# One ring of seven PSUM banks for scores, row maxima and projections in a fused attention and feed-forward kernel

## The chip, the cores and the metric

The kernel runs on one core of one Trainium2 chip. The metric is device time in microseconds (us) of one execution, and the number that stands for a kernel is the median of its runs. Engines are named as in the profile: PE is the matrix engine (PEld its weight loads, which overlap the matmuls), DVE the vector engine, ACT the scalar engine, POOL the general engine, SP the engine whose queue issues all the DMAs.

## What is computed

A block of a transformer on x of shape (4, 1024, 256) in float32: causal attention with 16 heads of width 16, then a feed-forward part with a Hadamard transform in it; each part has a layer norm ahead of it and a layer norm on its result, and adds to x.

```python
x = x + layernorm(attention(layernorm(x), Wq, Wk, Wv, Wo, bo))      # softmax(q k^T / 4, causal) v, then @ Wo.T + bo
up = silu(x' @ W1.T) * (x' @ W3.T)                                    # x' = layernorm(x), 1024 hidden columns
x = x + layernorm(fwht(up) @ W2.T)                                    # fwht: Walsh-Hadamard over the 1024 columns
```

## The kernel before

All of it is one hand-ordered program per engine; engines meet by semaphores alone. Each engine executes its list strictly in order, so a wait holds everything behind it.

**Units.** Attention works on 16 units t (4 batches times 4 groups of 4 heads). The other stages work on 16 tiles of 256 rows. `each_body` (L143) lists 22 bodies, t = -1 to 20. Body t does the attention of unit t (`second`), the row maxima of unit t + 1 (`maxima`), layer norm and q, k, v projections of tile t + 5 (`front`), output projection and layer norm of tile t - 4 (`wo_stage`), and feed-forward of tile t - 5 (`ffn_stage`), each where it exists. Bodies 0 to 3 have no output projection and no feed-forward; body 4 has the output projection alone of these two; bodies 5 to 10 have everything; 11 to 14 lack the front; 15 also lacks the maxima; 16 to 20 have only the last two stages.

**Steps and places.** A body with attention has 12 steps s (512 query columns against one block of 128 keys; steps 0 to 3 are the first query half, 4 to 11 the second) and two places in each, so 24 places. I write (s, place), or place number k = 2 s + place. At a place PE issues, in this order: the scores of two heads (`scores`, L573: two matmuls side by side in the row groups of the array, up to 512 columns); one piece of the maxima of the next unit (`max_piece`, L552: two matmuls, and on the diagonal two small mask matmuls, L570); what the plan puts there; and at place 1 the product of the probabilities of the step before with V (`pv`, L585, four matmuls side by side in the column groups). ACT turns the scores into probabilities (`exps`, L741); POOL zeroes the upper triangle on diagonal steps; DVE takes the row maximum of each half of a maxima piece (`reduce_piece`, L880), 552 ns on average.

**Uses.** The plan tables FULL, LATE, EARLY and TAIL (L72 to L99) say at which place each projection stands. Such a thing is called a use: "lnT" and "ln2T" (transposes of normalised rows), "qk" 0 and 1, "v", "attn" (output projection), "maxT" (the maxima transposed to rows), "ffn" 0 to 7 (gate and linear columns of one of 8 hidden chunks), and "down" (the last projection, 48 matmuls in two halves, at (8, 0) and (9, 1)). In FULL, ffn 0 to 7 stand at (0,0), (0,1), (1,1), (2,0), (3,0), (4,0), (6,0), (7,0), lnT at (2,1), ln2T at (10,0). `x_part` (L491) issues a use on PE; the `x_reader` of ACT (L688) and that of DVE (L856) read its result. An ffn use is read by ACT (tanh of the gate, L722) right after it, and by DVE (L874, then L877) one place later, behind that place's reductions; then ACT copies the high part and POOL computes the low part (L1013) of the hidden chunk. L877's semaphore is `f_h`, that of the low part `f_lo`; `c_lo` tells that DVE has read ln2T, `a_lo` that it has read lnT, `m_red` counts the reductions, `exp_done` the exps.

**PSUM.** There are 8 banks of 512 float32 columns. `Sp` has 2 banks for scores, `Vp` 1 for the product with V, `Xp` 2 for the uses, `Mp` 3 for the maxima. Scores wait for the exps of the place before:

```python
pe.wait_ge(exp_done, after(exp_done, 2 * NS * t + 2 * s + p))          # L578, each place
pe.wait_ge(m_red, after(m_red, 2 * NM * t + n - MB + 1))               # L559, each half n of a maxima piece
```

A half of a maxima piece thus waits for the reduction three halves back; a use waits for the reader of the use two before it (`x_read`, L483). In bodies 16 to 20 the uses have all five banks of `Xp` and `Mp`.

**The loop through memory.** At the end of body t - 1 the attention result is copied out of PSUM (`copy_o`), stored to DRAM, and from there body t loads the softmax denominators (`load_denominators`, L356). DVE inverts them in `reciprocals` (L847), which in FULL stands at (2, 0), behind that place's reductions and ahead of its reading of ffn 2. The reciprocals go through DRAM once more and come back for `normalise_o` (L851) at (3, 1).

## Time and profile before

| what | value |
|---|---|
| median of 3 runs | 1152.42 us (1145.0 to 1163.54) |
| the profiled execution | 1142.66 us |
| its span, first to last instruction | 1140.9 us |
| mean granted PE clock | 0.911 of full |
| start of bodies 0, 5, 11, 15 | 106.8, 343.0, 718.5, 954.8 us |
| length of a body: 1 / 7 / 13 / 15 | 43.4 / 61.6 / 58.5 / 52.3 us |
| after the last attention, bodies 16 to 20 | 133.9 us |

Times in the trace count from the span's start. A row of the timeline gives start, duration, engine, line, operation and tiles, and in brackets how long the engine sat idle before it and what ended that. PE's records overlap, so a busy share of PE above 80% does not say that it is at its limit; the start of the next instruction says more.

### The profile page before, as it was taken

Reading aid. Unit: us, or ns where it says so; the run is one execution under the profiler, and the core shown is the slowest. Engines: PE = TensorE matmul, PEld = TensorE weight load, DVE = VectorE, ACT = ScalarE, POOL = GpSimd, SP = SyncE. Lnnn points to the kernel's source line nnn. Section 1 sums busy time; section 2 is a strip of 40 time slices with the busy share of each in tenths; the row PEclk is TensorE's granted clock in tenths of the full one; section 3 lists DMA queues with packets and bytes.
Section 4 is the critical chain, followed back from the end, with each engine's and each line's share of the span. In section 5 each row is a group of like instructions: output and inputs, shape, how many; then the busy total and the mean of one; then the engine's idle time right before and its main releaser. Section 6 shows DMA issues by size and latency. Waiting matters only on the chain.

```text
span 1140.9 us, 18845 instructions
## 1 busy us (share of the span) xinstructions
PE 944.9 (83%) x6928; PEld 634.7 (56%) x6928; DVE 681.7 (60%) x1719; ACT 530.2 (46%) x909; POOL 311.0 (27%) x526
## 2 busy tenths in 40 slices
PE   3759888888787979899898989798889898868886
PEld 2635434434345656566666566565555555558876
DVE  6327466566475667667666766576657574235653
ACT  2202455555353645464454545364546454533433
POOL 0052031121212232323223232232323323223433
PEclk9856889889698999999899999898989898988998
DMA  4523512312222222131312222211111111111110
GB/s 126 186 101 116 159 61 93 126 57 99 78 91 81 90 77 102 50 118 58 118 41 75 82 95 82 78 38 67 48 67 49 61 53 49 37 48 39 39 39 19
DMA packets 75597, 88.20 MB, mean 77 GB/s; under 512 B 9073, under 2 KB 57842, under 8 KB 75506
## 3 DMA queue, kind: packets, MB, share of 16 engines
q1 hardware_dynamic: 75506, 87.00, 22.3%
q8 instruction: 55, 0.90, 0.3%
q14 instruction: 36, 0.29, 0.1%
HBM read 48.45 MB, written 38.01 MB: 76 GB/s over the span
## 4 chain that ended last, share of the span: by engine, by line
PE 48%; DMA 16%; ACT 11%; SPq 9%; DVE 9%; issue 5%; POOL 1%; POOLq 0%; ACTq 0%; DVEq 0%
PE XMp L478 16%; PE Sp L581 9%; ACT Pt L746 8%; PE Vp L598 8%; DMA o_scratch<-On 7%; PE XMp L546 6%; PE XMp L560 5%; SPq L340 5%; DVE m L887 2%; DMA r_scratch<-dr 2%; PE XMp L570 2%; SPq L348 2%; DMA oT_hi<-r_scratch 2%; ACT work L737 1%; DVE work L877 1%
## 5 line engine op out<-in xcount | busy, mean ns | idle before, releaser
L887 DVE TENSOR_REDUCE m<-XMp 128x1 f32<-128x512 f32 (+3 forms) x768 | 388.4, 552 | 287.1 <-PE XMp L570 190.3
L746 ACT ACTIVATE Pt<-Sp 128x1024 f32<-128x1024 f32 (+3 forms) x384 | 309.9, 807 | 178.9 <-PE Sp L581 177.7
L581 PE MATMUL Sp<-Qs,Ks 50*128 50x512 f32 (+3 forms) x768 | 178.9, 462 | 72.4 <-ACT Pt L746 68.8
L581 PEld LDWEIGHTS Sp<-Qs,Ks 50*128 50x128 f32 x768 | 75.6, 193 | 233.5 <-ACT Pt L746 166.5
L560 PE MATMUL XMp<-Ks,Qs 48*128 48x512 f32 (+3 forms) x768 | 171.1, 381 | 30.7 <-DVE m L887 16.5
L598 PE MATMUL Vp<-Pt,Vg 128*32 128x512 f32 (+3 forms) x1536 | 178.9, 527 | 1.2 <-POOL Pt L1006 1.2
L478 PE MATMUL XMp<-nT_hi,w_hi 128*128 128x256 f32 x512 | 118.5, 315 | 40.0 <-DVE work L877 33.8
L1003 POOL TENSOR_TENSOR spare_p<-spare_p 1x1 f32<-1x1 f32 x128 | 24.3, 190 | 419.7 <-ACT Pt L746 419.7
L1013 POOL TENSOR_TENSOR hh_lo<-work,hh_hi 128x256 fp32r<-128x256 f32 x128 | 94.7, 740 | 120.1 <-ACT hh_hi L686 120.0
L560 PEld LDWEIGHTS XMp<-Ks,Qs 48*128 48x128 f32 x768 | 94.4, 204 | 49.1 <-DVE m L887 31.0
L478 PEld LDWEIGHTS XMp<-nT_hi,w_hi 128*128 128x128 f32 x512 | 85.4, 208 | 45.8 <-DVE work L877 36.5
L478 PE MATMUL XMp<-nT_lo,w_hi 128*128 128x256 f32 x512 | 109.3, 298 | 0.0
L478 PE MATMUL XMp<-nT_hi,w_lo 128*128 128x256 f32 x512 | 108.7, 296 | 0.0
L722 ACT ACTIVATE work<-XMp 128x256 f32<-128x256 f32 x128 | 48.4, 379 | 100.0 <-PE XMp L478 99.5
L686 ACT ACTIVATE hh_hi<-work 128x256 fp32r<-128x256 f32 x128 | 53.0, 414 | 78.5 <-DVE work L877 77.8
L990 POOL TENSOR_TENSOR rs<-ve,mhalf 128x2 f32<-128x2 f32 x64 | 44.5, 695 | 155.3 <-DVE ve L823 154.9
L478 PEld LDWEIGHTS XMp<-nT_lo,w_hi 128*128 128x128 f32 x512 | 86.4, 208 | 0.0
L478 PEld LDWEIGHTS XMp<-nT_hi,w_lo 128*128 128x128 f32 x512 | 86.1, 207 | 0.0
L1006 POOL TENSOR_SCALAR_AFFINE_SELECT Pt<-Pt 128x512 f32<-128x512 f32 x128 | 80.0, 625 | 0.0
L546 PE MATMUL XMp<-w_hi,hh_hi 128*128 128x256 f32 x256 | 73.8, 288 | 5.2 <-POOL hh_lo L1013 5.2
L570 PE MATMUL XMp<-maskB,identB 128*128 128x128 bf16 x512 | 78.0, 238 | 0.0
L874 DVE SCALAR_TENSOR_TENSOR hw<-work,XMp 128x256 f32<-128x256 f32 x128 | 52.4, 410 | 38.1 <-ACT work L722 36.9
(100 smaller groups left out, 1264.9 us busy)
## 6 DMA issues: line engine op xcount, KB each, us to landing
Qs<-qk_scratch SPq DMA_DIRECT2D x136, 96.0 KB
Ks<-qk_scratch SPq DMA_DIRECT2D x136, 96.0 KB
qk_scratch<-qk_hi SPq DMA_DIRECT2D x16, 512.0 KB, 2.8
qk_scratch<-qk_lo SPq DMA_DIRECT2D x32, 256.0 KB, 3.2
qk_scratch<-qk_hi SPq DMA_DIRECT2D x32, 256.0 KB, 3.2
o_scratch<-On SPq DMA_DIRECT2D x32, 256.0 KB, 4.9
work<-in_x SPq DMA_DIRECT2D x21, 256.0 KB, 3.0
work<-o_scratch SPq DMA_DIRECT2D x32, 128.0 KB
```

What stands on the lines that cost most here:

```text
L340: sp.dma_start(dst[par][64 * half:64 * half + 48, p, n * CH:(n + 1) * CH].bitcast(F32), qk_dram[(t // 4) % B, kind + g // 2, :, rows, n * ...
L478: mm = nc.tensor.matmul(dst, left[lh][:, k, lcols], right[rh][:, k, rcols], start=(n == 0), stop=stop and n == 3 * k_chunks - 1)
L546: mm = nc.tensor.matmul(half, hh[lh][:, k, i * P:(i + 1) * P], w2[rh][:, k, :], start=(k == 0 and n == 0), stop=(k == NF - 1 and n == 2))
L560: mm = nc.tensor.matmul(Mp[:, n % MB, 0:w], Qs[par][lo:lo + 48, p, i * P:(i + 1) * P], Ks[par][lo:lo + 48, p, k0:k0 + w], start=True, stop ...
L570: nc.tensor.matmul(Mp[:, (2 * k + half) % MB, w - P:w], identB[:], maskB[:], start=False, stop=True).then_inc(m_full, 1)
L581: mm = nc.tensor.matmul(Sp[:, half, 0:n], Ks[par][lo:lo + 50, p, kb * P:(kb + 1) * P], Qs[par][lo:lo + 50, p, q0:q0 + n], start=True, stop ...
L598: mm = nc.tensor.matmul(Vp[32 * h:32 * h + 32, CH - n:CH], Vg[par][:, kb, h, :], Pt[:, s % 2, h, 0:n], start=(kb == 0), stop=(kb == 4 * c ...
L686: return nc.scalar.activation(dst, src, ACT.Copy, **kw)
L746: nc.scalar.activation(Pt[:, s % 2, 2 * p:2 * p + 2, 0:n], Sp[:, :, 0:n], ACT.Exp, scale=SCALE).then_inc(exp_done, 1)
L887: nc.vector.tensor_reduce(dst, Mp[:, n % MB, 0:w], AX.X, ALU.max, negate=True).then_inc(m_red, 1)
L1006: nc.gpsimd.affine_select(out=v, in_=v, compare_op=ALU.is_ge, fill=0.0, base=0, pattern=[[0, HG], [1, P]], channel_multiplier=-1).then_inc ...
L1013: nc.gpsimd.tensor_tensor(hh[1][:, j, :], hf[:, j % 2, :], hh[0][:, j, :].bitcast(F32), ALU.subtract)\
```

## The change

`Sp`, `Xp` and `Mp` are gone. One tensor `Rp` of seven banks serves all of scores, maxima and uses. `ring_of_banks` walks the whole program in PE's order when the kernel is built. Scores, a maxima piece (both halves together) and the Hadamard products take two neighbouring banks, any other use takes one. Each takes the bank, or neighbouring pair, whose latest holder was handed out longest ago, and PE waits, ahead of its first matmul, for the readers of the former holders of its banks (`wait_for_banks`). The waits at the start of a body are dropped. "down" becomes two uses of one bank each, read by two ACT copies of 256 columns in place of one of 512; the order of PE is otherwise the same. ACT's tanh gains a wait for DVE's reading of the tanh two before it.

```diff
+RING = 7
-     (8, 0): ("down", 0), (10, 0): ("ln2T", 0), (11, 0): ("v", 0)},
-    {("down", 0): (9, 1), ("v", 0): (11, 1)},
+     (8, 0): ("down", 0), (9, 1): ("down", 1), (10, 0): ("ln2T", 0), (11, 0): ("v", 0)},
+    {("v", 0): (11, 1)},
...
+    banks, former, last = {}, {}, {b: (-1, None) for b in range(RING)}
+    for n, (use, count) in enumerate(order):
+
+        chosen = min((range(b, b + count) for b in range(RING + 1 - count)),
+                     key=lambda group: (max(last[b][0] for b in group), sum(last[b][0] for b in group)))
+        banks[use] = list(chosen)
+        former[use] = [u for i, u in enumerate(last[b][1] for b in chosen) if u and u not in [last[b][1] for b in chosen[:i]]]
+        last.update({b: (n, use) for b in chosen})
...
-        Sp = ctx.enter_context(nc.psum_tensor("Sp", [P, 2, 512], F32))
-        XMp = ctx.enter_context(nc.psum_tensor("XMp", [P, 2 + MB, 512], F32))
+        Rp = ctx.enter_context(nc.psum_tensor("Rp", [P, RING, 512], F32))
...
+            def read(kind, j, n):
+
+                return {"lnT": (a_lo, n + 1), "qk": (a_qklo, 2 * n + j + 1), "v": (a_vout, n + 1), "had": (had_out, j + 1),
+                        "maxT": (m_row, 2 * n + j + 1), "attn": (c_raw, n + 1), "ln2T": (c_lo, n + 1),
+                        "ffn": (f_h, 8 * n + j + 1), "down": (f_raw, 2 * n + j + 1),
+                        "score": (exp_done, 2 * NS * n + j + 1), "max": (m_red, 2 * NM * n + 2 * j + 2)}[kind]
+
+            def wait_for_banks(*use):
+                for before in FORMER[use]:
+                    s, n = read(*before)
+                    pe.wait_ge(s, after(s, n))
...
+                wait_for_banks("max", k, t)
                 for half in range(2):
-                    lo, n = 64 * half, 2 * k + half
-                    if not (isinstance(t, int) and t == 0 and n < MB):
-                        pe.wait_ge(m_red, after(m_red, 2 * NM * t + n - MB + 1))
...
-                pe.wait_ge(exp_done, after(exp_done, 2 * NS * t + 2 * s + p))
+                wait_for_banks("score", 2 * s + p, t)
...
-                    if j >= 2 and not maxima:
+                    if j >= 2:
                         act.wait_ge(f_w, 8 * f + j - 1)
```

What moves is the waits. On PE in body 1, at places (7, 0) and (7, 1) (`Sp` or `Rp<-Qs,Ks` are scores, `XMp` or `Rp<-Ks,Qs` maxima, `Vp` the product with V), before:

```order
L581 MATMUL Sp<-Qs,Ks 128x512 [waits exp_done]
L581 MATMUL Sp<-Qs,Ks 128x512
L560 MATMUL XMp<-Ks,Qs 128x128 [waits m_red,stacked0_K11,stacked0_Q11]
L560 MATMUL XMp<-Ks,Qs 128x128 [waits m_red]
L570 MATMUL XMp<-maskB,identB 128x128 x2
L581 MATMUL Sp<-Qs,Ks 128x512 [waits exp_done]
L581 MATMUL Sp<-Qs,Ks 128x512
L560 MATMUL XMp<-Ks,Qs 128x512 [waits m_red] x2
L598 MATMUL Vp<-Pt,Vg 32x512 [waits exp_done]
L598 MATMUL Vp<-Pt,Vg 32x512 x3
```

and with the change:

```order
L624 MATMUL Rp<-Qs,Ks 128x512 [waits exp_done,m_red]
L624 MATMUL Rp<-Qs,Ks 128x512
L603 MATMUL Rp<-Ks,Qs 128x128 [waits exp_done,stacked0_K11,stacked0_Q11]
L603 MATMUL Rp<-Ks,Qs 128x128
L613 MATMUL Rp<-maskB,identB 128x128 x2
L624 MATMUL Rp<-Qs,Ks 128x512 [waits m_red]
L624 MATMUL Rp<-Qs,Ks 128x512
L603 MATMUL Rp<-Ks,Qs 128x512 [waits exp_done,m_red]
L603 MATMUL Rp<-Ks,Qs 128x512
L641 MATMUL Vp<-Pt,Vg 32x512 [waits exp_done]
```

The wait for the exps of the place before has moved from the scores to the maxima piece behind them; the scores now wait for reductions of two places back.

On PE in body 7, at (7, 0) to (8, 0), the second stretch: before, with ffn 7 (`XMp<-nT_..`) between:

```order
L581 MATMUL Sp<-Qs,Ks 128x512 [waits exp_done]
L581 MATMUL Sp<-Qs,Ks 128x512
L560 MATMUL XMp<-Ks,Qs 128x128 [waits m_red,stacked0_K11,stacked0_Q11]
L560 MATMUL XMp<-Ks,Qs 128x128 [waits m_red]
L570 MATMUL XMp<-maskB,identB 128x128 x2
L478 MATMUL XMp<-nT_hi,w_hi 128x256 [waits m_row]
...
L581 MATMUL Sp<-Qs,Ks 128x512 [waits exp_done]
L581 MATMUL Sp<-Qs,Ks 128x512
L560 MATMUL XMp<-Ks,Qs 128x256 [waits m_red] x2
```

and with the change:

```order
L624 MATMUL Rp<-Qs,Ks 128x512 [waits m_red,f_h]
L624 MATMUL Rp<-Qs,Ks 128x512
L603 MATMUL Rp<-Ks,Qs 128x128 [waits exp_done,stacked0_K11,stacked0_Q11]
L603 MATMUL Rp<-Ks,Qs 128x128
L613 MATMUL Rp<-maskB,identB 128x128 x2
L512 MATMUL Rp<-nT_hi,w_hi 128x256 [waits m_red]
...
L624 MATMUL Rp<-Qs,Ks 128x512 [waits m_red]
L624 MATMUL Rp<-Qs,Ks 128x512
L603 MATMUL Rp<-Ks,Qs 128x256 [waits f_h,exp_done]
L603 MATMUL Rp<-Ks,Qs 128x256
```

The scores of place (7, 0) now wait for `f_h`, DVE's reading of ffn 6 of two places back, and the maxima piece of (8, 0) for that of ffn 7.

On PE in body 7, at (2, 0) and (2, 1): before, ffn 3 waits for `f_h` of ffn 2 and the scores behind it for exps alone:

```order
L560 MATMUL XMp<-Ks,Qs 128x128 [waits m_red]
L570 MATMUL XMp<-maskB,identB 128x128 x2
L478 MATMUL XMp<-nT_hi,w_hi 128x256 [waits f_h]
...
L478 MATMUL XMp<-nT_hi,w_lo 128x256 x2
L581 MATMUL Sp<-Qs,Ks 128x256 [waits exp_done]
```

and with the change:

```order
L603 MATMUL Rp<-Ks,Qs 128x128
L613 MATMUL Rp<-maskB,identB 128x128 x2
L512 MATMUL Rp<-nT_hi,w_hi 128x256 [waits exp_done]
...
L512 MATMUL Rp<-nT_hi,w_lo 128x256 x2
L624 MATMUL Rp<-Qs,Ks 128x256 [waits m_row,f_h]
```

The wait for ffn 2 has moved behind ffn 3, to the scores of (2, 1).

## Rows read from the trace of the kernel before

**Rows 1.** The page's busy time of each engine.

```profile
PE 944.9 (83%) x6928; PEld 634.7 (56%) x6928; DVE 681.7 (60%) x1719; ACT 530.2 (46%) x909; POOL 311.0 (27%) x526
```

**Rows 2.** By stretch: length, busy PE, PEld, DVE, ACT, POOL; PE clock, DMA share, GB/s.

```profile
156.50:199.90 43.40, 36.23 (x274) 17.53 (x270) 28.49 (x65) 23.97 (x33) 9.67 (x19) 0.92 0.26 92
...
469.80:531.40 61.60, 54.52 (x438) 37.47 (x434) 41.61 (x106) 31.81 (x56) 17.83 (x31) 0.97 0.24 83
...
837.10:895.60 58.50, 51.72 (x396) 34.08 (x392) 37.94 (x94) 29.98 (x52) 17.42 (x30) 0.93 0.16 55
...
954.80:1007.10 52.30, 44.58 (x302) 29.03 (x302) 13.64 (x43) 29.53 (x51) 15.14 (x27) 0.91 0.13 45
```

**Rows 3.** PE's waits in body 7 (469.8 to 531.4): total, times, longest.

```profile
PE XMp L478 <- DVE work L877: 3.7, 2, 3.1
PE Sp L581 <- ACT Pt L746: 2.5, 5, 0.7
PE XMp L560 <- DVE m L887: 0.9, 1, 0.9
```

**Rows 4.** The same for body 1, body 13 and body 15.

```profile
PE Sp L581 <- ACT Pt L746: 6.7, 11, 0.9
...
PE Sp L581 <- ACT Pt L746: 3.5, 7, 0.8
...
PE Sp L581 <- ACT Pt L746: 7.4, 8, 2.3
```

**Rows 5.** Timeline of body 1, places (6, 1) to (7, 1), steps without a use.

```profile
181.18 0.51 PE L581 MATMUL Sp<-Qs,Ks 50*128 50x512 f32 x2
...
181.73 1.02 ACT L746 ACTIVATE Pt<-Sp 128x1024 f32<-128x1024 f32 x1 [0.69 <-PE Sp L581]
...
182.81 0.50 PE L581 MATMUL Sp<-Qs,Ks 50*128 50x512 f32 x2 [0.66 <-ACT Pt L746]
...
183.15 0.40 PE L560 MATMUL XMp<-Ks,Qs 48*128 48x512 f32 x2
```

**Rows 6.** Timeline of DVE in body -1, from 70 to 107 us.

```profile
74.51 1.02 DVE L887 TENSOR_REDUCE m<-XMp 128x1 f32<-128x384 f32 x2 [0.66 <-PE XMp L570]
...
102.28 4.88 DVE L887 TENSOR_REDUCE m<-XMp 128x1 f32<-128x512 f32 x8 [0.64 <-PE XMp L570]
```

**Rows 7.** Timeline of body 7, places (2, 0) and (2, 1).

```profile
482.33 0.35 DVE L849 RECIPROCAL dr<-dn 128x32 f32<-128x32 f32 x1 [1.27 <-DMA dn<-o_scratch]
...
483.00 0.42 DVE L877 TENSOR_TENSOR work<-hw,XMp 128x256 f32<-128x256 f32 x1
...
483.48 0.80 PE L478 MATMUL XMp<-nT_hi,w_hi 128*128 128x256 f32 x2 [3.07 <-DVE work L877]
...
486.34 0.46 PE L581 MATMUL Sp<-Qs,Ks 50*128 50x256 f32 x2
```

**Rows 8.** Timeline of body 7, places (7, 0) to (8, 0).

```profile
507.52 0.50 PE L581 MATMUL Sp<-Qs,Ks 50*128 50x512 f32 x2
...
508.35 0.42 DVE L877 TENSOR_TENSOR work<-hw,XMp 128x256 f32<-128x256 f32 x1
...
512.61 0.42 DVE L877 TENSOR_TENSOR work<-hw,XMp 128x256 f32<-128x256 f32 x1
512.69 0.28 PE L560 MATMUL XMp<-Ks,Qs 48*128 48x256 f32 x2
```

**Rows 9.** Timeline of body 7, places (5, 0) and (10, 0) to (11, 0).

```profile
498.81 0.42 DVE L877 TENSOR_TENSOR work<-hw,XMp 128x256 f32<-128x256 f32 x1
498.87 0.50 PE L581 MATMUL Sp<-Qs,Ks 50*128 50x512 f32 x2
...
524.36 2.48 DVE L887 TENSOR_REDUCE m<-XMp 128x1 f32<-128x512 f32 x4 [3.02 <-PE XMp L560]
...
525.07 0.52 PE L560 MATMUL XMp<-Ks,Qs 48*128 48x512 f32 x2
...
526.31 0.33 PE L581 MATMUL Sp<-Qs,Ks 50*128 50x128 f32 x2
...
526.76 0.68 DVE L810 TENSOR_TENSOR nT_lo<-XMp,nT_hi 128x512 fp32r<-128x512 f32 x1
```

More of the change, by code:

```diff
@@ L41 @@
 LEAD = 16
-MB = 3
+RING = 7
 STEPS = [(c, kb) for c in range(S // CH) for kb in range(4 * c + 4)]
@@ L84 @@
      (3, 1): ("ffn", 4), (4, 1): ("ffn", 5), (5, 0): ("attn", 0), (5, 2): ("maxT", 0), (6, 0): ("ffn", 6),
-     (7, 0): ("ffn", 7), (8, 0): ("down", 0), (10, 0): ("ln2T", 0)},
-    {("down", 0): (9, 1)}, FULL.places, FULL.lo_before, FULL.lo_after)
+     (7, 0): ("ffn", 7), (8, 0): ("down", 0), (9, 1): ("down", 1), (10, 0): ("ln2T", 0)},
+    {}, FULL.places, FULL.lo_before, FULL.lo_after)
 EARLY = Plan(
@@ L113, in uses_of, with tile_of @@
     uses = plan_of(second, maxima, front, wo_stage or ffn_stage).uses
-    order = [uses[k] for k in sorted(uses)]
-    return {u: n for n, u in enumerate(u for u in order if has.get(u, has.get(u[0])))}
-def ring(maxima):
-    return 2 if maxima else 2 + MB
+    return {u: at for at, u in uses.items() if has.get(u, has.get(u[0]))}
+def tile_of(kind, j, t):
+    return {"lnT": t + 5, "qk": t + 5, "v": t + 5, "maxT": t + 1 - j, "attn": t - 4, "ln2T": t - 4, "ffn": t - 5, "down": t - 5}[kind]
 def diagonal(s):
@@ L156, in each_body, with ring_of_banks, body @@
     body(20, 0, False, False, False, False, True)
+def ring_of_banks():
+    order = [((kind, j, a), 1) for a in range(4) for kind, j in FRONT_USES] + [(("had", n, 0), 2) for n in range(2)]
+    def body(t, par, second, maxima, front, wo_stage, ffn_stage):
+        uses = uses_of(second, maxima, front, wo_stage, ffn_stage)
+        for s in range(NS):
+            for place in range(2):
+                if second:
+                    order.append((("score", 2 * s + place, t), 2))
+                if maxima:
+                    order.append((("max", 2 * s + place, t + 1), 2))
+                for spot in (0,) if place == 0 else (1, 2):
+                    order.extend(((kind, j, tile_of(kind, j, t)), 1) for (kind, j), at in uses.items() if at == (s, spot))
+    each_body(body)
+    banks, former, last = {}, {}, {b: (-1, None) for b in range(RING)}
[5 more added lines that the diff above has]
+        last.update({b: (n, use) for b in chosen})
+    return banks, former
+BANKS, FORMER = ring_of_banks()
 def block(nc, x, wqT, wkT, wvT, woT, bo, w1T, w3T, w2T, had, ident, upper, out):
@@ L600, in pv @@
                 mm.then_inc(pv_done, 1)
[L602 to L614 removed]
             def body(t, par, second, maxima, front, wo_stage, ffn_stage):
[L617 to L620 removed]
+                uses, plan = uses_of(second, maxima, front, wo_stage, ffn_stage), plan_of(second, maxima, front, wo_stage)
                 def use_half(s, place, i):
[L623 to L629 removed]
+                    for (kind, j), at in uses.items():
+                        if (s, place) == (plan.halves.get((kind, j), at) if i else at):
+                            x_part(kind, j, i, tile_of(kind, j, t))
                 for s in range(NS):
@@ L754, in body @@
             def body(t, par, second, maxima, front, wo_stage, ffn_stage):
-                numbers, plan = uses_of(second, maxima, front, wo_stage, ffn_stage), plan_of(second, maxima, front, wo_stage)
+                uses, plan = uses_of(second, maxima, front, wo_stage, ffn_stage), plan_of(second, maxima, front, wo_stage)
                 for s in range(NS):
@@ L772, in body @@
                             u = plan.read.get((s, spot))
-                            if u in numbers:
-                                x_reader(*u, numbers[u] % ring(maxima), t + 5, t + 1, t - 4, t - 5, maxima=maxima)
+                            if u in uses:
+                                x_reader(*u, tile_of(*u, t))
                     if isinstance(t, int) and t == -1 and s == 8:
@@ L901, in body @@
             def body(t, par, second, maxima, front, wo_stage, ffn_stage):
-                numbers, plan = uses_of(second, maxima, front, wo_stage, ffn_stage), plan_of(second, maxima, front, wo_stage)
+                uses, plan = uses_of(second, maxima, front, wo_stage, ffn_stage), plan_of(second, maxima, front, wo_stage)
                 c, f = t - 4, t - 5
```

148 lines of the change are left out of this document (63 added, 85 removed).

## Prediction

> **What bounds the kernel now.** I read the page's busy shares first. PE is busy 83% of the span, DVE 60%, ACT 46% [rows 1], so PE's order is the spine and the question is where it stops. The table by stretch then shows that the program is made of stages with different slack. Body 1 has 36.2 us of PE in 43.4, body 7 has 54.5 in 61.6, body 13 51.7 in 58.5, body 15 44.6 in 52.3 [rows 2]. No stage leaves PE more than about 7 to 8 us of visible idle time per body. That is the most that removed waits can give back, and the waits of PE say whose it is. In body 1 it is nearly all scores waiting for exps, 6.7 us in 11 waits [rows 4]. In body 7 only 2.5 us are of that kind; 3.7 us are ffn uses waiting for DVE (L877), and 0.9 us is a maxima piece waiting for a reduction [rows 3]. The reader should see that the kernel has two different loops: PE and ACT in the early bodies, PE and DVE in the full ones.
>
> **The ring is not deep.** A place hands out 2 banks for scores, 2 for maxima and 17 times in 24 (FULL) one for a use, 4.7 on average, from 7. A holder therefore comes round after about one and a half places. I listed, for each thing in the program, the former holders of its banks. In bodies 0 to 3, 22 of 24 maxima pieces wait for the exps of the place before, and 21 of 24 scores for the reductions of two places back. In bodies 5 to 10, per body, 16 maxima pieces and 10 scores wait for exps of the place before, 9 maxima pieces for both reductions of the piece before, and 14 scores or maxima pieces for the reader of a use of two places back. The last kind is new. Before, a use waited for a use; nothing else did.
>
> **Term 1, the exp loop.** From one scores start to the next is 1.63 us where nothing else is in the way: 0.55 us to the exp's start, 1.02 us of exp, then 0.06 us [rows 5]. With the change the scores go ahead and the maxima piece waits instead. It stands 0.34 us behind the scores (182.81 to 183.15 [rows 5]). So each of these waits shrinks by one pair of matmuls, 0.34 us, and does not vanish: place (s, 1) still cannot do its maxima piece and its product with V before the exp of (s, 0) is done. Body 1 has 11 such waits, some shorter or with narrower matmuls; I take 2.2 us per body of the 6.7, so -9 us for bodies 0 to 3. Bounds: 0, and -27 if all waits go (4 times 6.7). Body 4, like them in its exps but with a memory loop of its own: -1.5, from -5 to +2.
>
> **Term 2, the fill.** In body -1 there are only maxima, and DVE is the limit. Between its reductions DVE idles again and again for 0.2 to 0.7 us until a masked piece is ready; the rows show the first and last of some ten such breaks with 0.66 and 0.64 us [rows 6], since three banks let PE run only one and a half pieces ahead. With pairs from seven banks PE is two pieces ahead and the breaks close: -4 us, from -6 to 0. The Hadamard products and the four front tiles: 0, since a 17 us wait of DVE for the first pieces, for data from memory, follows either way.
>
> **Term 3, the full bodies, 5 to 10.** (a) Before (2, 1). ffn 3 starts at 483.48, when DVE has read ffn 2, and DVE was held by the denominators from memory until 482.33 [rows 7]. That transfer counts from the end of the body before, so what is gained or lost ahead of it is absorbed, as long as it is under the 1.27 us that DVE sat idle. With the change ffn 3 is done in that hole and the scores of (2, 1) wait in its place; that wins the 1.4 us that 12 matmuls take (2.8 us as it is, because the clock had dropped: 483.48 to 486.34 [rows 7]). But the reciprocals take a second trip through memory and come back for `normalise_o` just as DVE is ready for it, so I count only 0.3 us of it as kept.
> (b) Behind (4, 0). Here I put each new wait against the trace: when does the reader end, when did the waiting instruction start before? The scores of (7, 0) started at 507.52, the reading of ffn 6 ends at 508.77 (508.35 + 0.42): with 0.07 us for the semaphore 1.3 us late [rows 8]. The maxima piece of (8, 0) started at 512.69, the reading of ffn 7 ends at 513.03: 0.4 us late for its first record and 0.65 for its weight load [rows 8]. The scores of (5, 0): 499.23 against 498.87, 0.4 us [rows 9]. The scores of (11, 0): 527.44 against 526.31, 1.2 us [rows 9]. The maxima piece of (10, 1), started at 525.07, waits for both reductions of (10, 0), the first half of the four that take 2.48 us from 524.36, so until 525.60: 0.6 us, 0.7 for its weight load [rows 9]. That of (6, 1) is a tenth or two late in the same way. That is some 4.3 us of new waits. Against them stand the exp waits behind (4, 0), three of 0.4 to 0.5 us, that shrink, and the 0.9 us of the last maxima piece [rows 3]. Going through (7, 0) to the next body by hand with the durations of these rows, where new waits also cover old ones, the stretch comes out 0.15 us shorter from the scores of (7, 0) on, after those scores have been put off by 1.3 us. Net: -0.3 + 0.4 + 0.15 + 1.35 - 0.15 = +1.45 us per body, +8.7 us for six. Bounds: -2 (all visible exp waits go, nothing new binds) and +4 (all 4.3 stay, 0.3 is won) per body, so -12 to +24.
>
> **Term 4, bodies 11 to 14.** The same uses with LATE's places; 3.5 us of exp waits [rows 4] and the same late readers, in other pairs. I take +1.5 per body, +6; bounds -4 to +12. **Term 5, body 15.** No maxima, so the scores have a ring of three pairs to themselves: their 7.4 us of waits [rows 4] can mostly go, but ACT itself waits for DVE and the memory loop; -4, from -7.4 to 0. **Term 6, the rest.** PE's waits there are for other data than banks; the two copies of "down" (an ACT operation on 1024 columns takes 1.02 us [rows 5], so one on 512 some 0.5 as an estimate, and of it now overlaps the second half's matmuls) win -0.5, from -3 to +1. The extra copy costs ACT some 0.2 us per body, beside 30 us of idle ACT in each [rows 2]. The new wait of tanh is for a reading two uses back, long done.
>
> **Sum.** -9 - 1.5 - 4 + 8.7 + 6 - 4 - 0.5 = -4.3 us on the profiled execution of 1142.7, so 1138.4. The median of the three runs is 9.8 us above that execution; on that scale it is 1148.
>
> **The clock.** Body 1 ran at 0.92, body 7 at 0.97 [rows 2]; the low level, 1.2 of 2.4 GHz, came in body 7 behind the 3.07 us wait of ffn 3, whose matmuls then took twice their time [rows 7]. The change cuts that wait in pieces of 1 to 2 us. If the drop stays away, up to 1.5 us per body is won, mostly absorbed by the second trip through memory. I put nothing for it.
> The Trainium skill, "TensorE: Matmul & The Clock Gate", section "A second HAM failure mode: psum-queue depth-cycling", speaks against such a ring: a kernel that cycled through PSUM banks left PE short idles between groups of matmuls, and its clock went up and down. Here the trace has drops where PE has its many short waits (body 1, 0.92) and fewer in the full bodies, so it half agrees.
> The Trainium skill, "Perfetto Trace Analysis", section "Optimizing Tensor Performance", says that independent groups should rotate through banks so that the reading of one overlaps the matmuls of the next. By this rule alone the exp waits would go. The rows above show only a third of them going, as a maxima piece behind the scores still waits.
>
> **Rivals.**
> A, faster: the run-ahead frees more than one pair of matmuls. For it: in body 1 DVE and ACT are busy only 28.5 and 24.0 of 43.4 us, so neither would be the limit. Against it: the list of former holders. All exp waits of bodies 0 to 3 go (-27), body 15 gives 7, the fill 4, bodies 5 to 14 come out even: -38 on 1152, 1115 us; at half of it 1133.
> B, slower: from scores that wait for DVE's reading of a use. The place is (5, 0), (7, 0), (8, 0), (10, 1) and (11, 0) in ten bodies; the price 4.3 us per body of new waits; it decides if PE does not win it back, that is if the old waits of ACT stay as they are while the new ones come on top. Bodies 5 to 10 at +4, 11 to 14 at +3, the early ones at -2 in all: +34, 1186 us; at two thirds 1175.
> C, slower by the clock, the mechanism of short waits: if bodies 5 to 14 fell from 0.95 to body 1's 0.92 and a little below, some 5% of PE's 54 us in ten bodies, +27 and the sum's -4: 1175 us.
> D, nothing happens: new waits are met anyway, old ones come back elsewhere, 1152 us. It is inside the forecast.
>
> **How the numbers follow.** A measurement of this kernel can tell about 2% (23 us) from no change. Forecast with D: 0.62; A: 0.24, most of it near its half; B: 0.10; C: 0.04. The forecast is 1148 us. Terms 1 and 3 carry the width: 1117 to 1178 leaves out the far halves of A, B and C. Faster by over 2% 0.24, within 2% 0.62, slower by over 2% 0.14.
>
> **What would show it.** In the profile after, exps' share of PE's waits should be at the maxima pieces, not at the scores, and in body 1 be about two thirds of before; body 1 should be near 41 us. In body 7 the scores should show waits for L877's successor of 1 to 1.5 us at (7, 0) and for nT_lo at (11, 0), and the body should be 62 to 64 us long, with no 3 us wait at (2, 0). DVE in body -1 should run without breaks. It is wrong if body 1 shrinks by more than 5 us (A), if body 7 grows beyond 65 (B), or if the clock of bodies 5 to 10 falls below 0.93 (C).

## The result and the profile after

The changed kernel takes 1176.95 us (median of 4 runs, 1169.73 to 1179.39), the kernel before 1154.12 in the runs beside it (1145.0 to 1163.54): a ratio of 1.0214, 95% interval 1.0131 to 1.0297. It is slower by some 24 us. I had forecast 1148 with a range up to 1178 and most of the chance on no visible change. The ratios, here and below, leave out the executions of a kernel that fell in a slower state, so a ratio can differ a little from that of the medians beside it. The profiled execution of the changed kernel has a span of 1168.0 us against 1140.9, and a mean granted PE clock of 0.897 against 0.911. It lies 7 us below the median of its kernel and that of before 11 us below its own, so the tables by body, which compare these two, add up to 27 us.

The busy times of the page hardly moved: DVE has 6 us less, ACT 3 more, and PE's 12 more are the same 6928 matmuls at a lower clock [rows 1].

```profile
PE 956.9 (82%) x6928; PEld 642.7 (55%) x6928; DVE 675.4 (58%) x1719; ACT 532.8 (46%) x925; POOL 310.2 (27%) x526
```

So the time has to be looked for by stretch. These are the lengths in the two profiled executions, body by body from the start of one to that of the next, beside what I had predicted:

| stretch | before | after | difference | predicted |
|---|---|---|---|---|
| load to the first maxima | 71.1 | 68.7 | -2.4 | 0 |
| body -1 (fill) | 35.7 | 29.1 | -6.5 | -4 |
| bodies 0 to 3 | 181.5 | 172.1 | -9.4 | -9 |
| body 4 | 54.7 | 57.6 | +2.9 | -1.5 |
| bodies 5 to 10 | 375.5 | 406.4 | +30.9 | +8.7 |
| bodies 11 to 14 | 236.2 | 251.4 | +15.2 | +6 |
| body 15 | 52.3 | 48.2 | -4.1 | -4 |
| bodies 16 to 20 | 133.9 | 134.4 | +0.5 | -0.5 |

The early bodies and the end came out near the forecast, the start better than it, the full bodies did not. The windows of bodies 1, 8, 13 and 15 show it (columns as in [rows 2]):

```profile
148.90:189.39 40.49, 36.63 (x273) 17.79 (x270) 28.04 (x65) 23.47 (x33) 9.67 (x19) 0.92 0.28 99
...
529.50:598.54 69.04, 59.69 (x437) 41.17 (x433) 41.79 (x106) 32.68 (x57) 17.77 (x31) 0.90 0.21 74
...
863.09:923.13 60.04, 51.72 (x396) 33.48 (x392) 37.82 (x96) 30.35 (x53) 17.10 (x30) 0.95 0.16 55
...
985.37:1033.60 48.23, 42.16 (x298) 28.54 (x294) 13.61 (x42) 29.02 (x52) 15.04 (x26) 0.89 0.15 51
```

Body 8 of the kernel before, to stand beside the second line:

```profile
531.40:594.60 63.20, 55.56 (x438) 37.83 (x434) 41.76 (x106) 31.94 (x56) 17.81 (x31) 0.95 0.24 81
```

DVE has the same work to 0.03 us and ACT 0.7 us more, yet the body is 5.8 us longer and the clock 0.90. PE's own busy time is 4.1 us more for the same matmuls. Over bodies 5 to 10 together, before and after:

```profile
343.05:718.55 375.50, 328.94 (x2597) 225.08 (x2594) 249.57 (x636) 190.45 (x334) 105.65 (x185) 0.96 0.24 81
```

```profile
327.54:733.93 406.39, 350.61 (x2598) 238.50 (x2594) 246.47 (x636) 194.45 (x340) 105.37 (x185) 0.92 0.22 75
```

Of the 30.9 us, 21.7 are busy time of PE on the same matmuls and 9.2 are idle time. PE's waits in body 8 of the changed kernel say on what (total, times, longest):

```profile
PE Rp L512 <- DVE work L895: 2.7, 1, 2.7
PE Rp L603 <- DVE work L895: 2.7, 3, 1.7
PE Rp L624 <- DVE work L895: 1.6, 2, 1.2
PE Rp L624 <- DVE nT_lo L827: 1.3, 1, 1.3
PE Rp L603 <- DVE m L905: 0.5, 1, 0.5
PE Rp L624 <- DVE xT_lo L827: 0.2, 1, 0.2
```

L603 is maxima, L624 scores, L512 a use. No wait for an exp is left; before, bodies 7 [rows 3] and 8 have five each, 2.5 us. In their place scores and maxima wait for DVE's reading of a use (L895, L827), 5.8 us in all, where before only a use did. In body 1, where no ffn use stands, the waits for exps have moved to the maxima pieces and shrunk from 6.7 us to 2.1:

```profile
PE Rp L603 <- ACT Pt L763: 2.1, 6, 0.5
PE Rp L512 <- DVE xT_lo L827: 1.0, 1, 1.0
...
```

And in body -1 DVE runs 25 reductions in one stretch where before there was a break after every two to eight [rows 6]:

```profile
85.12 13.17 DVE L905 TENSOR_REDUCE m<-Rp 128x1 f32<-128x384 f32 x25 [0.71 <-PE Rp L613]
```

### The profile page after: what moved, and what is told of

Read it like the earlier page. It is cut to its first block, busy times and chain, and to the rows that moved or that the text cites. A ratio compares the mean times of both kernels' runs of the same rounds, so it can differ in the third digit from the quotient of the medians.

```text
span 1168.0 us, 19252 instructions
## 1 busy us (share of the span) xinstructions
PE 956.9 (82%) x6928; PEld 642.7 (55%) x6928; DVE 675.4 (58%) x1719; ACT 532.8 (46%) x925; POOL 310.2 (27%) x526
## 3 DMA queue, kind: packets, MB, share of 16 engines
q1 hardware_dynamic: 75506, 87.00, 21.9%
## 4 chain that ended last, share of the span: by engine, by line
PE 48%; DMA 15%; DVE 15%; SPq 9%; issue 7%; ACT 5%; POOL 2%; POOLq 0%; DVEq 0%; ACTq 0%
PE Rp L512 17%; PE Vp L641 7%; PE Rp L624 7%; PE Rp L603 6%; DVE m L905 6%; DMA o_scratch<-On 6%; PE Rp L589 5%; ACT Pt L763 3%; SPq L374 3%; DMA r_scratch<-dr 3%; PE Rp L613 2%; SPq L382 2%; DVE work L895 2%; DMA oT_hi<-r_scratch 2%; DVE hw L892 2%
## 5 line engine op out<-in xcount | busy, mean ns | idle before, releaser
L905 DVE TENSOR_REDUCE m<-Rp 128x1 f32<-128x512 f32 (+3 forms) x768 | 387.6, 551 | 322.3 <-PE Rp L613 223.0
L763 ACT ACTIVATE Pt<-Rp 128x1024 f32<-128x1024 f32 (+3 forms) x384 | 307.0, 807 | 163.4 <-PE Rp L624 159.2
L603 PE MATMUL Rp<-Ks,Qs 48*128 48x512 f32 (+3 forms) x768 | 159.2, 409 | 73.3 <-DVE work L895 27.7
L624 PE MATMUL Rp<-Qs,Ks 50*128 50x512 f32 (+3 forms) x768 | 177.3, 460 | 49.0 <-DVE work L895 28.8
L624 PEld LDWEIGHTS Rp<-Qs,Ks 50*128 50x128 f32 x768 | 76.1, 194 | 203.7 <-DVE m L905 72.9
L512 PE MATMUL Rp<-nT_hi,w_hi 128*128 128x256 f32 x512 | 120.4, 320 | 26.0 <-DVE work L895 19.7
L603 PEld LDWEIGHTS Rp<-Ks,Qs 48*128 48x128 f32 x768 | 81.6, 203 | 107.1 <-issue 40.1
L512 PE MATMUL Rp<-nT_hi,w_lo 128*128 128x256 f32 x512 | 111.8, 303 | 0.0
L512 PE MATMUL Rp<-nT_lo,w_hi 128*128 128x256 f32 x512 | 111.8, 303 | 0.0
L512 PEld LDWEIGHTS Rp<-nT_hi,w_hi 128*128 128x128 f32 x512 | 87.7, 213 | 31.7 <-DVE work L895 22.1
L512 PEld LDWEIGHTS Rp<-nT_hi,w_lo 128*128 128x128 f32 x512 | 89.2, 215 | 0.0
L512 PEld LDWEIGHTS Rp<-nT_lo,w_hi 128*128 128x128 f32 x512 | 88.6, 213 | 0.0
```

Of the source, the lines that this page charges most:

```text
L512: mm = nc.tensor.matmul(dst, left[lh][:, k, lcols], right[rh][:, k, rcols], start=(n == 0), stop=stop and n == 3 * k_chunks - 1)
L603: mm = nc.tensor.matmul(pair("max", k, t)[:, half, 0:w], Qs[par][lo:lo + 48, p, i * P:(i + 1) * P], Ks[par][lo:lo + 48, p, k0:k0 + w], sta ...
L624: mm = nc.tensor.matmul(pair("score", 2 * s + p, t)[:, half, 0:n], Ks[par][lo:lo + 50, p, kb * P:(kb + 1) * P], Qs[par][lo:lo + 50, p, q0: ...
L763: nc.scalar.activation(Pt[:, s % 2, 2 * p:2 * p + 2, 0:n], pair("score", 2 * s + p, t)[:, :, 0:n], ACT.Exp, scale=SCALE).then_inc(exp_done, 1)
L905: nc.vector.tensor_reduce(dst, pair("max", k, t)[:, half, 0:w], AX.X, ALU.max, negate=True).then_inc(m_red, 1)
```

## Where the full bodies lose it

I lined up the starts of the scores of each place in bodies 7 to 10, measured from the start of the body, and took after minus before, as a mean of the four. The lag is what the changed kernel is behind (+) or ahead (-) by then:

```
scores of place   (2,0)  (2,1)  (3,0)  (4,0)  (4,1)  (5,0)  (7,0)  (8,0)  (8,1)  (9,1)  (10,1)  (11,0)  end
lag, us           +2.8   -1.4   -2.0   -1.4   +2.0   +3.1   +4.4   +3.4   +4.5   +3.9   +4.3    +6.3    +6.1
```

Four places carry most of it. **(1, 1)**: the maxima piece waits 1.73 us for the reading of an ffn use, and the use behind it runs at the low clock. In body 8 of the changed kernel:

```profile
537.29 0.42 DVE L895 TENSOR_TENSOR work<-hw,Rp 128x256 f32<-128x256 f32 x1
...
537.76 0.49 PE L603 MATMUL Rp<-Ks,Qs 48*128 48x512 f32 x2 [1.73 <-DVE work L895]
...
538.28 0.78 PE L512 MATMUL Rp<-nT_hi,w_hi 128*128 128x256 f32 x2
```

The first pair of ffn 2 lasts 0.78 us; such a pair (that of ffn 5) at full clock lasts 0.50 in a run below. That loss is won back at (2, 1), as predicted: the 3 us wait of [rows 7] is gone. **(4, 1)**: at (4, 0) PE arrives 1.4 us ahead and meets the loop through memory:

```profile
552.28 0.50 PE L624 MATMUL Rp<-Qs,Ks 50*128 50x512 f32 x2
...
554.27 0.69 DVE L871 TENSOR_TENSOR work<-work,oT_hi 128x512 f32<-128x512 f32 x1 [2.71 <-DMA oT_hi<-r_scratch]
...
555.33 0.42 DVE L895 TENSOR_TENSOR work<-hw,Rp 128x256 f32<-128x256 f32 x1
...
555.81 0.80 PE L512 MATMUL Rp<-nT_hi,w_hi 128*128 128x256 f32 x2 [2.74 <-DVE work L895]
...
558.67 0.53 PE L624 MATMUL Rp<-Qs,Ks 50*128 50x512 f32 x2
```

DVE sits 2.71 us for the reciprocals from memory, `normalise_o` (L871) and the reading of the use before stand behind it, and ffn 5 waits 2.74 us. Then its twelve matmuls last from 555.81 to 558.67, 2.86 us, at the low level of the clock. A lead of 1.4 us has become a lag of 2.0. **(7, 0)** and **(11, 0)**: scores that wait for a use's reader. (At (11, 0) 0.5 us of waiting for a reduction, ahead of the maxima piece of (10, 1), comes on top.)

```profile
571.35 0.42 DVE L895 TENSOR_TENSOR work<-hw,Rp 128x256 f32<-128x256 f32 x1
...
571.82 0.50 PE L624 MATMUL Rp<-Qs,Ks 50*128 50x512 f32 x2 [1.21 <-DVE work L895]
...
591.60 0.68 DVE L827 TENSOR_TENSOR nT_lo<-Rp,nT_hi 128x512 fp32r<-128x512 f32 x1
...
592.43 0.33 PE L624 MATMUL Rp<-Qs,Ks 50*128 50x128 f32 x2 [1.26 <-DVE nT_lo L827]
```

Two theories came out of this. W: the new waits from (4, 1) on cost what they show. Q: the waits before (4, 0) delay the rows of the maxima and, behind them in SP's queue, the reciprocals, so that the loop through memory comes late. SP's queue in body 8 of the changed kernel:

```profile
540.28 0.59 SPq L396 DMA_DIRECT2D dn<-o_scratch  x1
542.09 2.68 SPq L382 DMA_DIRECT2D Qs<-mrow  x4
544.81 0.40 SPq L350 DMA_DIRECT2D xa<-in_x  x1
545.32 0.41 SPq L402 DMA_DIRECT2D work<-in_x  x1
545.77 1.30 SPq L405 DMA_DIRECT2D work<-o_scratch  x2
547.12 0.45 SPq L410 DMA_DIRECT2D r_scratch<-dr  x1
550.62 1.22 SPq L414 DMA_DIRECT2D oT_hi<-r_scratch  x2
```

The denominators (`dn`) are loaded at 540.28, and DVE has inverted them by 543.98 (543.64 + 0.34). The store of the reciprocals is issued only at 547.12, behind the maxima's rows, which waited 1.2 us for `mrow`, and four loads.

## The experiments

The runs beside each had the kernel before at 1144.4 to 1153.1 us, so I compare ratios; a difference to the changed kernel is one of ratios, times 1152.

**1 and 2. The new waits alone, on the kernel before.** Its banks stay as they are; PE gets the waits that the ring has added, on readers of uses. Early: those of (1, 0) and (1, 1) in bodies 5 to 14. Late: those from (4, 1) on. The ring's three at (2, 1), (3, 0) and (3, 1) are in neither set.

```diff
+EXTRA = {
...
+    ('score', 14, 5): [('ffn', 6, 0)],
+    ('max', 16, 6): [('ffn', 7, 0)],
+    ('score', 22, 5): [('ln2T', 0, 1)],
...
+            def extra_waits(*user):
+                for kind, j, n in EXTRA.get(user, ()):
+                    s, m = {"ffn": (f_h, 8 * n + j + 1), "ln2T": (c_lo, n + 1), "lnT": (a_lo, n + 1),
+                            "qk": (a_qklo, 2 * n + j + 1)}[kind]
+                    pe.wait_ge(s, after(s, m))
...
+                extra_waits("max", k, t)
...
+                extra_waits("score", 2 * s + p, t)
```

> The kernel before with its old banks, and PE waits added: in bodies 5 to 14, at places (1, 0) and (1, 1) only, the scores or the maxima piece wait for DVE's reading of ffn 0 or ffn 1, as in the changed kernel (20 waits). Nothing else is changed. Theory L (the loop): the maxT transposition stands behind this wait, so the copy of its rows comes 2 to 3 us later, SP's queue issues the loads of the memory loop late, and normalise_o and ffn 5 behind it; with a second stretch of low PE clock each body gets 1.5 to 3 us longer, +15 to +30 us in all. Rival R (what I predicted): everything ahead of (2, 1) is absorbed in the wait for the denominators, 0 to +3 us.

> The kernel before with its old banks, and PE waits added: in bodies 5 to 14, from place (4, 1) on, the scores or maxima piece wait for DVE's reading of a use (ffn, ln2T, qk, lnT) of two places back, where the changed kernel has that wait (45 waits in ten bodies). Theory W (new waits on readers): +3 to +4 us per body, +30 to +40 us. My predicted reckoning: 1.5 us per body, +15 us. Rival C (the clock or something else than these waits): under +8 us.

Early: 1157.96 us, 0.9962 (0.9909 to 1.0015): no loss that can be told from none, as rival R said; in the profile bodies 5 to 14 are 4.5 us longer. Late: 1189.14 us, 1.0315 (1.0255 to 1.0375), +36 us, so theory W holds. The profile puts less of it on the waits: bodies 5 to 14 are 27.5 us longer than before (20.7 in 5 to 10, 6.8 in 11 to 14), 0.6 us for each of the 45 waits. Another 12.8 us lie in bodies 0 to 3, which this run leaves as they were and which ran at a lower clock (the last section comes back to that). Step by step, in bodies 7 to 10, the late waits repeat the changed kernel: scores of (7, 0) +1.40 us where it has +1.38, (7, 1) -0.51 and -0.52, (8, 0) -0.50 and -0.50, (8, 1) +1.00 and +1.06. The waits of body 8 are those of the trace above, beside what is left of the old ones:

```profile
PE XMp L525 <- DVE work L932: 4.2, 2, 3.6
PE Sp L636 <- DVE work L932: 1.8, 2, 1.3
PE Sp L636 <- ACT Pt L801: 1.7, 3, 0.7
PE Sp L636 <- DVE nT_lo L865: 1.2, 1, 1.2
PE XMp L614 <- DVE work L932: 0.7, 1, 0.7
```

**3. Both sets.** Do they add up to more than each?

> The kernel before with both sets of added waits, the early ones of e_wait_early and the late ones of e_wait_late. If they add, 1153 + 36 + 0 = 1189 us. If the early ones cost only in company of late ones (by putting off the loop through memory), 1195 to 1203. If they come to less than 1189, the rest of the loss of the changed kernel comes from its run-ahead into the loop and the clock, not from the waits.

1183.08 us, 1.0316 (1.0249 to 1.0382): the same as the late ones alone. In the profile bodies 5 to 14 are 31.4 us longer, where 4.5 and 27.5 make 32.0. The two sets do not interact, in the old banks.

**4. The ring only outside bodies 4 to 14.** In these, scores keep two banks, uses two, maxima three, half by half, as before; the divided "down" and the wait of tanh stay.

```diff
+FIXED = range(4, 15)
...
+        if fixed:
+            groups = [(0, 1)] if count == 2 else [(2,), (3,)]
```

> The changed kernel, but in bodies 4 to 14 the seven banks are handed out as in the kernel before (two for scores, two in turn for uses, three in turn for the halves of the maxima, each half with a wait of its own); the ring is used in the start, bodies -1 to 3 and 15 to 20. The divided down and tanh's wait stay everywhere. If the loss lies in the banks of the full bodies: 1154 - 9 (start and body -1) - 9 (bodies 0 to 3) - 4 (body 15) = 1132 us, within 5. If it lies in the divided down or tanh's wait, the bodies 5 to 14 stay 3 us or more longer each and the time is 1160 or more.

1129.07 us, 0.981 (0.9753 to 0.9866): as expected, the ring is worth some 22 us (15 to 28) outside bodies 4 to 14. In the profile bodies 5 to 14 are as before to 0.1 us on average (single ones to 2.3), the time ahead of body 0 is 8.9 us shorter, bodies 0 to 3 are 1.6 shorter and what follows body 14 is 2.6 shorter. So the divided "down" and the wait of tanh cost nothing there, and the whole loss is how banks are handed out in the full bodies: which bank, and in pairs for the maxima.

**5. The ring, with a rest for slow banks.** A bank that ffn, lnT, qk or ln2T held is handed out as if it had been taken three hand-outs later.

```diff
-        last.update({b: (n, use) for b in chosen})
+        last.update({b: (n + (REST if use[0] in ("ffn", "lnT", "qk", "ln2T") else 0), use) for b in chosen})
```

> The changed kernel, but in the ring a bank whose holder is read by DVE late (ffn, lnT, qk, ln2T) counts as handed out three hand-outs later than it was, so it rests longer. Waits of scores or maxima for such a reader two places back fall from 10 to 0.7 per full body; waits of maxima for the reductions of the place before rise from 9 to 13. Theory W: bodies 5 to 14 lose most of their 46 us of extra time, 1135 to 1148 us. Rival P (pairs of maxima waiting for both reductions of the place before are what costs): no better than the changed kernel, 1170 or more. Rival C (clock drops from many short waits): in between, 1155 to 1170, with a PE clock in the full bodies that stays under 0.94.

1138.62 us, 0.9895 (0.9836 to 0.9955), 37 us below the changed kernel: theory W again, and rival P, for which the pairs of the maxima were what costs, is out. In body 8 the waits for use readers are down from 8.5 us to 0.3. But PE arrives at (4, 0) 4.3 us ahead and all of that is given back: the scores of (4, 1) stand for the exp, and that for the loop through memory (that exp stands, on ACT, behind a copy that needs DVE's reading of a use, and this behind `normalise_o`, for which DVE waits 3.37 us).

```profile
PE Rp L625 <- ACT Pt L764: 4.3, 3, 3.4
PE Rp L604 <- DVE m L906: 1.8, 1, 1.8
PE Rp L604 <- ACT Pt L764: 0.3, 1, 0.3
PE Rp L604 <- DVE work L896: 0.3, 1, 0.3
```

**6 to 9. SP's queue in another order.** The store of the reciprocals goes ahead of the maxima's rows, and these, now behind the four loads, ahead of the reload. Made on the changed kernel, on the kernel before, on the rest and on the ring outside.

```diff
-                if second:
+                if second and not wo_stage:
                     maxima_rows(t, par, 1)
...
                     load_o(t - 4, par)
+                    store_reciprocals(t - 4)
+                    maxima_rows(t, par, 1)
                     spread_reciprocals(t - 4)
```

> The changed kernel; in SP's queue, from body 4 on, the four copies of the second half's maxima rows (which wait for maxT 1) are issued behind the loads of the attention result and the store of the reciprocals, in place of ahead of them. Banks and PE are as in the changed kernel. Theory Q: in bodies 7 to 10 the maxT rows are ready 2 to 3 us later than before, hold SP's queue, and so put off the second trip of the reciprocals and ffn 5; with the new order normalise_o starts 2 us or more earlier, the 2.7 us wait of ffn 5 shrinks below 1 us, and bodies 5 to 14 get 2 to 3 us shorter each: 1147 to 1157 us. Rival: the second trip is not held by the queue but by the transfers or by DVE, 1172 to 1177.

> The kernel before with the same new order of SP's queue and nothing else. DVE there sat idle only 0.2 us for the reciprocals in half of the bodies, so earlier arrival helps little: 0 to -7 us (1146 to 1153). If it gains 15 us or more, the second trip was a limit of the kernel before too, and the loss of the changed kernel isn't told apart by it.

> The kernel of e_rest (late-read banks rest longer) with the new order of SP's queue. In e_rest the places ahead of (4, 0) ran 4.3 us ahead of the kernel before in each full body, and all of it was given back at (4, 0) to (5, 0). If the second trip of the reciprocals takes it back, 2 to 2.5 us per body come free here: 1112 to 1120 us. If something else does, 1133 or more.

> The kernel of e_hybrid (old banks in bodies 4 to 14, the ring elsewhere) with the new order of SP's queue. As for the kernel before, little: 1122 to 1130 us.

| kernel | us | ratio to before | interval |
|---|---|---|---|
| changed, new queue order | 1148.97 | 0.9987 | 0.9947 to 1.0027 |
| before, new queue order | 1141.86 | 0.9933 | 0.9887 to 0.9978 |
| rest, new queue order | 1100.81 | 0.9597 | 0.951 to 0.9684 |
| ring outside, new queue order | 1117.47 | 0.9735 | 0.9638 to 0.9832 |

The order of one queue, with no byte or matmul changed, is worth 26 us to the changed kernel, 8 to the kernel before, 9 to the ring outside and 34 to the rest, where I had expected 19 to 27. With the new order in both, the changed kernel is behind the kernel before by 6 us in place of 24. In the profiles of the changed kernel it gives back 17 us in bodies 5 to 10 and 7 in body 4, and nothing in 11 to 14. In bodies 7 to 10 it gives back 4.0 us each, and to the kernel before 0.04. In body 8 of the changed kernel with the new order the store follows the denominators by 3.2 us, where it took 6.8:

```profile
530.87 0.59 SPq L396 DMA_DIRECT2D dn<-o_scratch  x1
...
534.05 0.38 SPq L410 DMA_DIRECT2D r_scratch<-dr  x1
534.48 2.73 SPq L382 DMA_DIRECT2D Qs<-mrow  x4
537.56 1.28 SPq L416 DMA_DIRECT2D oT_hi<-r_scratch  x2
```

and at (4, 0) `normalise_o` has no wait, ffn 5 waits 0.66 us in place of 2.74, and its first pair runs 0.50 us in place of 0.80:

```profile
541.53 1.40 DVE L876 TENSOR_TENSOR work<-work,oT_hi 128x512 f32<-128x512 f32 x1
...
543.77 0.50 PE L517 MATMUL Rp<-nT_hi,w_hi 128*128 128x256 f32 x2 [0.66 <-DVE work L900]
```

**10 to 12. Which uses need the rest.** A rest for ffn 0 and 1 alone; for all others; and the second again with the new queue order.

```diff
-        last.update({b: (n, use) for b in chosen})
+        last.update({b: (n + (3 if use[0] == "ffn" and use[1] < 2 else 0), use) for b in chosen})
```

and for all others:

```diff
-        last.update({b: (n, use) for b in chosen})
+        last.update({b: (n + (3 if use[0] in ("lnT", "qk", "ln2T") or use[0] == "ffn" and use[1] > 1 else 0), use) for b in chosen})
```

> The changed kernel, with SP's queue as in it, where only the banks of ffn 0 and ffn 1 rest three hand-outs longer. The waits for ffn 0 and 1 at (1, 0) and (1, 1) are gone; those from (2, 1) on stay, if in part at other places. If the early waits were what made the loop late: the maxT rows come at 9 to 10 us from a body's start, normalise_o 1 us earlier, no second clock drop at (4, 0): 1177 - 20 = 1150 to 1163 us. If the early waits cost nothing (as in e_wait_early): 1170 or more.

> The changed kernel where the banks of ffn 2 to 7, lnT, qk and ln2T rest longer, and those of ffn 0 and 1 don't. The waits at (1, 0) and (1, 1) stay, all later ones but two are gone. Late waits cost 2.5 to 4 us per full body: 1177 less 25 to 36, so 1141 to 1152 us, above e_rest (1138.6) by what the early waits cost.

> The kernel of e_rest_others (early waits on ffn 0 and 1 stay, the late ones are gone) with the new order of SP's queue. With the old order the early waits cost 12 us (1150 against 1139). If they cost by way of the loop through memory, the new order hides them: within 5 us of e_sp_rest, 1098 to 1106. If they cost by themselves, 1110 to 1116.

The first alone: 1176.35 us, 1.021 (1.0135 to 1.0286), no gain over the changed kernel; that is the second branch of what I expected. The others alone: 1150.32, 1.0008 (0.9967 to 1.0048). The others with the new queue: 1110.38, 0.9679 (0.9607 to 0.975), against 0.9597 with all. So a rest for ffn 0 and 1 is worth 13 us on top of the other, 9 with the new queue order, and nothing by itself. By body, the profiles say more than these totals. With the old queue order the early waits cost 12.1 us in bodies 5 to 10 (395.2 against 383.1) and 2.2 in 11 to 14; with the new order 1.0 (369.4 against 368.4) and 8.1. So in bodies 5 to 10 the new order does hide them, as it should if they cost by way of the loop through memory; what they cost in 11 to 14 is open. The first run broke half of theory Q. With it the rows of the maxima are on time, yet the reciprocals still come later than PE, because their store stands behind the four row transfers and four loads whether these have waited or not:

```profile
548.07 0.59 SPq L396 DMA_DIRECT2D dn<-o_scratch  x1
548.70 2.66 SPq L382 DMA_DIRECT2D Qs<-mrow  x4
...
553.71 0.45 SPq L410 DMA_DIRECT2D r_scratch<-dr  x1
...
560.68 0.69 DVE L871 TENSOR_TENSOR work<-work,oT_hi 128x512 f32<-128x512 f32 x1 [3.23 <-DMA oT_hi<-r_scratch]
```

The denominators were inverted at 550.48 (DVE's reciprocal at 550.13, 0.35 us), and the store went out 3.2 us later. `normalise_o` starts 23.3 us after the start of the body, against 24.8 in the changed kernel; but PE, too, is earlier, and ffn 5 waits 3.28 us.

**13 and 14. More of it.** A rest of five in place of three; and, with the rest of three, one bank for each half of a maxima piece, with a wait of its own.

```diff
-REST = 3
+REST = 5
```

```diff
+        if use[0] == "max":
+            banks[use] = []
+            for half in range(2):
+                b = min(range(RING), key=lambda b: last[b][0])
+                banks[use].append(b)
+                former[use + (half,)] = [last[b][1]] if last[b][1] else []
+                last[b] = (n + half / 2, use + (half,))
```

> The kernel of e_sp_rest with a rest of 5 hand-outs in place of 3. Maxima wait for the reductions of the place before 15 times in a full body in place of 13; no late-read use is waited for two places back. 1100 us within 8 either way: three was enough.

> The kernel of e_sp_rest where each half of a maxima piece takes a bank of its own, not a neighbouring pair, and waits for its own former reader only. If waits for both reductions of the place before cost anything, this gains 0.5 us per body or more: 1085 to 1095 us. If not, 1098 to 1104.

1104.34 us, 0.9595 (0.954 to 0.965), and 1109.43, 0.9639 (0.9575 to 0.9704). The first is within what I expected, the second is no gain where I had 5 us or more if the paired waits cost anything. Neither is better than the rest of three with the new queue, 1100.81 us: that is the best version I found, 4% below the kernel before. Its clock is 0.926.

```profile
PE 923.5 (84%) x6928; PEld 615.5 (56%) x6928; DVE 680.1 (62%) x1719; ACT 528.0 (48%) x925; POOL 312.0 (28%) x526
```

## Why the prediction was wrong

**Right.** Term 1, the exp loop, was -9 and came to -9.4 over bodies 0 to 3. That it fits so well is in part luck: it is the difference of two executions, and these bodies take 181.5 to 194.3 us in the five profiles with the old banks and 172.1 to 179.9 in the ten with the ring and pairs of banks for the maxima. More of the waits vanished than I said, too (6.7 to 2.1 in body 1, I had 6.7 to 4.5), and body 1 shrank by 2.9 us only, since other waits and the clock took some. Term 5 was -4 and is -4.1. Term 2 had the mechanism, and its size was off (-4, measured -6.5, and -2.4 ahead of it for 0). Term 6 came out at +0.5 for -0.5. Of the waits of term 3b the predicted sizes were good: 1.3 us at (7, 0), trace 1.21; 1.2 at (11, 0), trace 1.26. Reading a new wait's end from the old trace works.

**What failed.** In bodies 7 to 10 a body is 6.1 us longer, for 1.45 in my sum. Of the 4.65 us between, 2.3 arise up to (4, 1), 0.6 at (5, 0) and 1.8 from (7, 0) on. Two steps of term 3 failed, and under both lies a third: the clock, for which I put nothing.

**Term 3a.** I wrote that the lead won at (2, 1) would be absorbed by the second trip through memory and counted 0.3 us as kept. Nothing is kept, and 3.4 us more are lost between (4, 0) and (4, 1). An arrival at a wait ahead of time is not neutral here. PE idles 2.7 us, and the twelve matmuls behind it run at the low clock, 2.86 us; with the wait at 0.66 us they are at the high one, twelve in 1.56 us (543.77 to 545.33). The queue order shows that the loop is the way by which this goes: at (4, 1) it takes away the whole step (-1.6 us of lag at (4, 0) and at (4, 1)). In all it gives 26 us back, against 8 for the kernel before, so some 18 of the 24 us hang on the loop; the intervals of the four ratios leave a dozen us either way. How the 2.0 us at (4, 1) divide can be read from one more run. As means of bodies 7 to 10, ffn 5 starts 25.58 us after the start of the body before, at 26.37 in the changed kernel and at 25.56 with the rest for ffn 0 and 1 alone (run 10); up to the scores of (4, 1) pass 1.58, 2.82 and 2.86 us. So in the changed kernel 0.8 us are a later start and 1.2 the clock. In run 10, where ffn 5 starts as in the kernel before, the lag of 1.3 us at (4, 1) is all clock.

**Term 3b.** "Going through (7, 0) to the next body by hand ... the stretch comes out 0.15 us shorter" failed. I had let the new waits be covered by old ones. From (7, 0) to (8, 1) they do cancel, as I said. But the 2 us lost at (11, 0) stay, and the stretch is 1.7 us longer. The kernel before with the late waits alone is 3.6 us longer per body in bodies 7 to 10 and 2.75 on average over 5 to 14; my sum had 1.45 for the body, my bound 4, and measured is 5.15 in bodies 5 to 10.

**The clock, and rival C.** I put nothing for the clock, and gave rival C 0.04. Its condition and its price both came true. Bodies 5 to 10 had between 0.95 and 0.97 and now have between 0.90 and 0.93. PE's busy time on the same matmuls grew by 21.7 us in bodies 5 to 10 and 5.0 in 11 to 14, 26.7 in all; C had 27, and 1175 us for the kernel. PE's idle time in bodies 5 to 10 grew by 9.2 us, 1.5 per body, close to my 1.45. So on the balance of idle time the sum was about right, perhaps by luck, since its parts were not; what it lacked is mostly matmuls at the low clock. The low clock comes with the waits and is no cause apart from them: the new queue order touches no matmul, and gives bodies 5 to 10 back 9.5 us of busy time and 7.7 of idle time. The late waits in the old banks cost bodies 5 to 10 5.9 us of busy time and 14.8 of idle time. No run changes the clock and leaves the waits, so a share for each cannot be given.

The Trainium skill, "TensorE: Matmul & The Clock Gate", section "A second HAM failure mode: psum-queue depth-cycling", warned of a kernel that cycles through banks. Its warning holds in the full bodies of this ring. It fails for the ring as such: with the rest and the new queue order the same seven banks are cycled through, and the clock is 0.95 in bodies 5 to 10 and 0.97 in 11 to 14, against 0.96 and 0.93 before. What decides is the waits, not that banks are cycled. The early bodies tell less. Bodies 2 and 3 went from 0.89 and 0.92 to 0.96 in the profile of the changed kernel, but have 0.84 and 0.88 in that of run 4, with the ring there too.

**Rival B.** Its mechanism is there: scores and maxima that wait for DVE's reading of a use. Its condition, that ACT's old waits stay while the new ones come on top, is not met: body 8 has no wait for an exp left. I had 0.10 for it.

**Term 4 and body 4** are the same errors: +1.5 per body was taken over from term 3, measured +3.8; body 4, for which I had only its exp waits (-1.5), has the memory loop and came to +2.9. With the new queue order body 4 is 6.8 us shorter, against 3.5 in the kernel before.

**The account.** In the profiles the changed kernel wins 21.9 us outside bodies 4 to 14 and loses 2.9 in body 4 and 46.1 in 5 to 14. In the old banks both sets of waits together cost these ten bodies 31.4 us, so about two thirds can be put down to these waits by themselves. The other 15 us come only in the ring. In bodies 7 to 10 they are 2.7 us each, 2.0 of them at (4, 1), where PE runs into the loop through memory. There the early waits matter, but not by themselves: without them alone the changed kernel is no faster. What makes the ring lose more at (4, 1) than the old banks with the same waits is open; the three waits between (1, 1) and (4, 1) were tested by no run of their own.

## What to carry to other kernels

When banks that are read soon and banks that are read late become one pool, work that never waited for the late reader begins to; a pool is to be handed out by when a bank is read, not by when it was taken, and a rest of three hand-outs was worth 37 us here. Ahead of counting a lead or a lag, ask which transfer through memory sets the next meeting point, and read the issuing queue entry by entry: a store behind four transfers that it does not need cost as much as the whole change (26 us beside 24). New waits can be sized well from the old trace, but count them as lost unless a named wait behind them on the same engine shrinks by as much, past the last meeting point with another engine. And price the matmuls behind each new wait at the low clock as well as at the high one: in the full bodies here that was the larger part of the loss.
